# A bf16 copy of the output-projection weights in HBM, and 192 matmuls left out

**Trace summary.** One profiled execution on the slowest core, in us unless ns is written; L12 is line 12 of the kernel. 1 busy time (PEld: TensorE's weight loads), 2 busy tenths in 40 slices (PEclk: granted clock), 3 DMA queues, 4 the chain that ended last, 5 costly groups with the idle time before them and its releaser, 6 DMA issues.

```text
span 2292.4 us, 17595 instructions; the slowest of 8 cores (2259.1 to 2292.4 us)
## 1 busy us (share of the span) xinstructions
PE 1256.2 (55%) x5703; PEld 546.2 (24%) x5788; DVE 768.4 (34%) x1246; ACT 325.8 (14%) x437; POOL 154.1 (7%) x240
## 2 busy tenths in 40 slices
PE   1133679950464266265266306887554715997564
PEld 0011246620221122022022102332111302333221
DVE  3333332044221311411310257997982052000202
ACT  0012122210110211211210111221001011220001
POOL 1000000000011111011111100110110000000000
PEclk9996789975688689579678757998776957999897
DMA  1111275136354354245345333553443321222333
GB/s 20 28 55 46 84 174 137 19 87 198 28 55 64 50 56 71 44 46 71 63 42 64 59 53 112 161 164 131 159 157 99 110 78 37 65 65 76 102 111 107
DMA packets 178386, 191.92 MB, mean 84 GB/s; under 512 B 83717, under 2 KB 124678, under 8 KB 178231
## 3 DMA queue, kind: packets, MB, share of 16 engines
q1 hardware_dynamic: 79000, 130.68, 18.5%
q0 software_dynamic: 99296, 60.12, 18.2%
HBM read 204.70 MB, written 29.36 MB: 102 GB/s over the span
## 4 chain that ended last, share of the span: by engine, by line
PE 31%; DVE 25%; DMA 24%; issue 12%; ACT 6%; DVEq 1%; SPq 0%; POOL 0%; ACTq 0%; POOLq 0%
PE PBIG L235 9%; PE PC L235 9%; DMA AW<-wgT 6%; PE PA L235 6%; DMA WSLB<-scr_pj 6%; DMA WSLB<-woT 5%; PE PD L235 4%; DVE FSCR L527 3%; DVE FSC L531 3%; DMA XT<-wpjT 3%; ACT AZQ L244 3%; DVE ST L366 2%; DVE ST L364 2%; DVE ISCR L524 2%; DMA XT<-x 2%
## 5 line engine op out<-in xcount | busy, mean ns | idle before, releaser
L235 PE MATMUL PBIG<-WSLB,AV 128*128 128x512 bf16 x500 | 143.2, 409 | 172.9 <-DMA WSLB<-scr_pj 107.4
L364 DVE BATCH_NORM_STATS2 ST<-PBIG 128x6 f32<-128x512 f32 x16 | 11.1, 695 | 589.7 <-PE PBIG L232 589.7
L235 PE MATMUL PBIG<-IDENT,AZQ 128*128 128x128 bf16 x192 | 30.6, 296 | 266.4 <-DVE AZQ L914 132.1
L235 PE MATMUL PC<-AY,AW 128*128 128x512 bf16 x240 | 96.2, 560 | 138.4 <-DMA AW<-wgT 109.8
L235 PE MATMUL PBIG<-AY,AW 128*128 128x512 bf16 x690 | 157.6, 379 | 20.5 <-DVE AW L534 16.7
L748 DVE TENSOR_TENSOR AGT<-PA,GATEE 128x512 bf16<-128x512 f32 x64 | 44.3, 691 | 297.5 <-ACT GATEE L244 160.6
L489 DVE TENSOR_REDUCE MXP<-XT 128x1 f32<-128x1024 f32 x64 | 78.0, 1220 | 129.3 <-DMA XT<-wfcT 85.2
L235 PE MATMUL PBIG<-WSLB,AGT 128*128 128x512 bf16 x250 | 69.7, 401 | 87.6 <-DMA WSLB<-woT 82.8
L235 PEld LDWEIGHTS PBIG<-WSLB,AV 128*128 128x128 bf16 x512 | 44.2, 100 | 266.1 <-issue 236.1
L235 PE MATMUL PC<-QQ,QKK 128*128 128x128 bf16 x32 | 4.0, 306 | 180.5 <-ACT AZQ L244 113.5
L244 ACT ACT_TABLE_LOAD x15 | 19.2, 1283 | 535.5 <-DVE SA L1091 234.4
(11 more groups left out here) (234 smaller groups left out, 1959.8 us busy)
## 6 DMA issues: line engine op xcount, KB each, us to landing
XT<-wfcT SPq DMA_DIRECT2D x64, 512.0 KB, 4.3
XT<-wpjT SPq DMA_DIRECT2D x64, 512.0 KB, 3.4
WSLB<-scr_pj SPq DMA_DIRECT2D x96, 256.0 KB, 2.6
AW<-wgT POOLq DMA_DIRECT2D x64, 256.0 KB, 4.7
WSLB<-woT POOLq DMA_DIRECT2D x64, 256.0 KB, 3.9
XT<-x SPq DMA_DIRECT2D x16, 512.0 KB, 3.3
LKT<-scr_x SPq DMA_DIRECT2D x32, 256.0 KB, 3.2
scr_fc<-AW POOLq DMA_DIRECT2D x32, 256.0 KB, 2.3
```

The lines of the kernel that those rows point to most:

```text
L235: e.matmul(o, a, b, start=s1, stop=s2))
L364: s1 = vop(lambda e: e.bn_stats(out=ST6[:, 0:6], in_=src[:, 0:512]), deps=deps)
```

**Timings so far.**

| | before |
|---|---|
| time, median of 2 runs | 2323.28 us (2306.89 to 2339.68) |
| the profiled execution | 2293.92 us |
| its span, slowest core | 2292.4 us |
| TensorE matmul busy | 1256.2 us (55%) |
| VectorE busy | 768.4 us (34%) |
| ScalarE busy | 325.8 us (14%) |
| chain that ended last | TensorE 31%, VectorE 25%, DMA 24%, issue 12% |
| of it, loads of woT | 5% |
| of it, loads of scr_pj | 6% |
| a woT tile from issue to landing (median, 64 of them) | 3.9 us |
| a scr_pj tile from issue to landing (median, 96 of them) | 2.6 us |
| mean granted TensorE clock of this core | 0.817 |

**Computes.**

```python
x = x + _layernorm(_L0_attn_ref(_layernorm(x), ...))   # gated attention in groups of 64
x = x + _layernorm(_L0_ffn_ref(_layernorm(x), ...))    # FFN, 8-bit fake-quantised weights, LoRA
# inside _L0_attn_ref:
x = _ln(x, ln1_w, ln1_b)
qk = _silu(x @ Wqk.T + bqk)
v = _silu(x @ Wv.T + bv)
...                                  # four rotary heads out of qk
attn = jax.nn.relu(quad_att) ** 2
quad_out = jnp.einsum('bgij,bgje->bgie', attn, vg)
lin_kv = jnp.einsum('bgnd,bgne->bde', lk, vg) / n
lin_out = jnp.einsum('bgnd,bde->bgne', lq, lin_kv)
gate = _silu(x @ Wg.T + bg)
out = gate * (qo + lo)
out = out @ Wo.T + bo                # Wo: 2048 rows of 1024 as the kernel holds it (woT)
return _ln(out, ln2_w, ln2_b)
# inside _L0_ffn_ref:
scale = jnp.max(jnp.abs(w)) / qmax   # of W_fc and of W_proj
```

**Patch.** The matmuls that nothing reads are taken out. One DMA on GpSimd's queue, behind the loads of the V weights, copies woT to a new bf16 tensor in HBM, and each block's output projection loads its tiles from this copy, on SyncE's queue.

```diff
+    wo_bf = nc.dram_tensor("scr_wo", [E, D], BF16, kind="Internal").ap()
...
-        for _d in range(48):
-            ham_tok = mm(IDENT[:, :], COS[:, 0:512], PA[:, 0:512],
-                         True, True, inc=(_d == 47),
-                         deps=last(ld_id, tables_done) if _d == 0 else ())
     y_done = ev_tok
...
     v_done = last(*v_evs)
+    spill_wo = dma("gpsimd", wo_bf, woT, deps=(), ctr_name="lps")
...
-            deps = last(lkt_done, v_done, pcd_free[0], pcd_free[1], ev_tok,
-                        ham_tok)
+            deps = last(lkt_done, v_done, pcd_free[0], pcd_free[1], ev_tok)
...
             wb = Ei % 2
-            wo_ld = dma("gpsimd", WSLB[:, wb * 1024:(wb + 1) * 1024],
-                        woT[Ei * 128:(Ei + 1) * 128, :],
-                        deps=last(wo_prev[wb]), ctr_name="wol")
+            wo_ld = dma("sync", WSLB[:, wb * 1024:(wb + 1) * 1024],
+                        wo_bf[Ei * 128:(Ei + 1) * 128, :],
+                        deps=last(wo_prev[wb], spill_wo), ctr_name="wol")
```

**Predicted.** It took TensorE's waits for output projection tiles and the idle matmuls delaying the QK projection as lying on the path to the end. 45 + 9 - 2, about 52 us, 55 with the clock: 2266 us, range 2238 to 2288.

**After the run.** Faster: a run takes 3.1% less time than it did.

The changed kernel takes 2231.38 us (median of 11 runs), the kernel before 2304.96 us (median of 10); the ratio is 0.9692, with a 95% interval of 0.9666 to 0.9718, so 3.1% faster, some 71 us of the executions compared. The comparison leaves out executions over 1.5% above the quickest of their kernel, or in which one die runs longer at a lower clock; the 2339.68 us in the first table, 2.2% above 2289.34 us, is one of those, so 2323.28 us was too high a base.

The account below looks back on a forecast made before the run.

Parts of the forecast that it names:

- the gain of the output projection: Four output projection loops: bf16 tiles through SyncE gain 0.75 to 0.9 us each over 14 tiles, 42 to 50 us.
- the gain of the matmuls left out: Behind the last transposes: idle matmuls delay the QK projection 11.5 us; about 9 us reach the end through V.
- the 3 us added in case the clock stays up: Whole kernel: some more gain if the clock stays up, raising the sum from about 52 us to 55.
- the first three sets: Idle matmuls behind the first three transpose groups: they lie in idle time while VectorE normalises the next group.
- The copy's price: Copy of Wo behind the last V weight load: takes 30 to 60 us, mostly before wpjT's loads; costs 0 to 5.
- The rival, a slow copy that holds the gate weights back: GpSimd's queue: slow copy delays first gate block from 594 to about 670 us; some 2345 us; over 2% slower 0.04.

**Why the prediction fell short.**

The forecast was a fall of 57 us, from 2323.28 to 2266 us, with 2238 us as the lower end; 2231.38 us came. The base was too high and the gain of the output projection too small, and against these the gain of the matmuls left out did not come. That the forecast fall lies near the 60.0 us of the mean span is in part luck: 10 us too little in one term and 7 us too much in another (no run tells apart the 3 us added in case the clock stays up).

**The output projection: right mechanism, sized too small.** The forecast was that each of 14 tiles in each of four loops gains 0.75 to 0.9 us once it is read as bf16 through SyncE, 45 us in all. The loops gained 54.7 us of the 60.0 by which the mean span of the cores fell, and this is the main cause of the measured 3.1%: with the copy and the new loads alone, the idle matmuls kept, the kernel took 2230.74 and 2233.27 us in the executions compared, and the four loops take 151.3 us as they do after the whole change (151.2), against 205.9 before. Between the issues of a loop's third and sixteenth tile, a tile took 3.30 us before, as the forecast had it, and 2.39 after (means of the 32 loops on the 8 cores): 0.91 us gained, just above the band, because the upper of the two values taken from the model, the loop of the second FFN projection (2.4 to 2.55 us a tile), was too slow. These 13 steps give 11.9 of the 13.7 us that a loop gained; 0.5 us were gained ahead of them and 1.4 us behind them, up to the end of the last tile's matmuls, more than the one further tile in the forecast's 14. The model by a loop of the same form in the same trace was sound.

**Two causes in one load.** The forecast took the new load as one thing. With the bf16 copy read through GpSimd, the loops take 174.1 us in sum: 31.8 us come from the bf16 form, whose tile lands after some 2.9 us where the f32 tile with its cast took 3.8, and a further 22.9 us from SyncE's queue. There each pair of tiles is rid of 0.48 us in which GpSimd, already released, has not begun its DMA instruction, and a tile lands after 2.6 us. The Trainium skill, "DMA: Bandwidth & Descriptors", section "SWDGE vs HWDGE vs iDMA", says that a DMA that casts has to go through GpSimd and a plain one can go through SyncE. Here the copy pays the cast once and thereby opens the other queue. The Trainium skill, "DMA: Bandwidth & Descriptors", section "Specifications", gives GpSimd's path a first-byte latency of about 1 us and SyncE's about 0.6. The 0.3 us between the landings here go the same way, but they are counted from the start of the DMA instruction, which takes 0.54 us on GpSimd and 0.32 us on SyncE, so these runs do not show that latency by itself.

**The matmuls left out: 9 us forecast, none arrived.** The forecast was that the last of the four sets of matmuls holds the QK projection back, that some 9 us of this reach the end through the V projection, and that the first three sets lie in idle time and cost nothing either way. The step that failed was "reach the end through the V projection". The start of the QK projection did move by 9.9 us (278.8 to 268.9), its own length grew by 1.7 us at the lower clock (14.6 to 16.3, mean of the cores; 2 were forecast), and V ended 7.4 us earlier (462.4 to 455.0). The next stage, VectorE's pass over wpjT (its search for the largest value, one load after another), took all of it back: it grew from 82.3 to 89.4 us, and the first gate product came at 596.8 us against 596.7. The forecast stopped at V and treated the pass as a fixed length; it waits for loads, and their landing was never priced as something that could move. With the matmuls left out alone the kernel was 0.5% slower (1.0017 to 1.0083), not 9 us faster: 4.2 us reached the first gate product, and the four loops over woT, still f32, then took 10.0 us more. The runs also speak against the price of nothing for the first three sets. In the changed kernel with these three put back and the last left out, the first gate product came at 591.0 us and the kernel took 2219.19 us (median of 4); with the three left out as well it came at 596.8 us (592.5 to 597.6 in the other kernels without any set) and the kernel took 2231.38 us. So part of the forecast 9 us arrives when only the last set is left out (591.0 us beside 596.8 with all four), and leaving out the sets priced at nothing seems to take it back. The stages are from one profiled execution each.

**What stretched the pass stays open.** It is not the copy, nor where tensors lie with one more of them in HBM: with no copy at all it took 87.9 us, with the copy moved to the program's start 90.3, and with the copy and all the idle matmuls 81.6. It is not only the pass's start: with the matmuls put back behind the last group it started at 488.0 us and took 85.3, with them behind the first three groups it started at 480.1 us and took 85.2. All four kernels without any of the matmuls showed 88 to 90 us and both with all of them 82 us, one profiled execution each. What the traces do show is slower landings while the DMA engines are not full. Core 0, where the pass grew most (77.7 to 91.5 us), in the middle of it (columns: stretch, length, busy us and counts of TensorE, its weight loads, VectorE, ScalarE and GpSimd, granted clock, DMA share, GB/s), before:

```profile
530.00:545.00 15.00, 0.00 (x0) 0.00 (x0) 7.43 (x7) 0.00 (x0) 0.00 (x0) 0.50 0.63 210
```

and after:

```profile
530.00:545.00 15.00, 0.00 (x0) 0.00 (x0) 5.82 (x6) 0.00 (x0) 0.00 (x0) 0.50 0.55 183
```

No other engine works there; the rate falls from 210 to 183 GB/s while the DMA engines are less busy. The view of the loads of wpjT on core 0 from 470 us on says the same, before:

```profile
DMA to landing us min/median/max: 3.1/3.3/4.9
```

and after:

```profile
DMA to landing us min/median/max: 3.7/4.4/5.0
```

Neighbouring cores change together (in the kernel before, 77.7 and 77.3 us on cores 0 and 1, 88.0 and 86.1 on cores 2 and 3), which suggests something that two cores share; this is argued from the pairing and not shown by a run. The Trainium skill, "HBM Reference", section "Specifications (TRN2)", says that two cores of a pair share one HBM domain; the pairing in the traces agrees. The Trainium skill puts a core's share there at about 358 GB/s, and the rates here, 183 to 210 GB/s, are well under it, so this share does not explain the loss. How the two cores of a pair lie to each other in time can't be read from these traces, and no run tried it.

**The copy's price: 0 to 5 us forecast, none seen.** It took 43.6 us from its issue to the release of the next DMA on its queue (4.2 MB written, 96 GB/s, inside the estimate of 70 to 140), at 418 us where the DMA share had been 0.15, and landed before the loads of wpjT resumed. With the copy at the program's start the kernel took 2226.27 us, the same within the intervals. The rival, a slow copy that holds the gate weights back, did not come: the gate weights went out at 462.8 us, as before, over 100 us ahead of their use.

**The base.** The forecast subtracted 57 us from 2323.28 us, the median of two runs; ten runs give 2304.96, and later rounds 2292.76 (13) and 2292.59 (7). Of the profiled execution before, 2293.92 us, a fall of 57 us would have been 2237. A time with a spread of 33 us over two runs should have been read beside the profiled one, and the range centred lower.

**What to carry to other kernels.**

A weight that is read several times through a casting DMA is worth one copy in the form that the matmul wants, if a stretch with idle DMA engines precedes its first use; two fifths of the gain here came from a second effect, that a load without a cast can leave GpSimd's queue. Size such a change by a loop of the same shape in the same trace, and add what the first and the last tile of each loop gain. A gain of time ahead of a stage that waits for loads from HBM isn't a gain yet: follow it to the next point that every later stage depends on. And work that lies in idle time may still matter when it is taken out: take it out by itself before pricing it at nothing.

**What the runs showed of the hardware.**

The column of the granted clock does not always tell at which level TensorE ran. With the idle matmuls left out it stands at 1.00 (2.4 GHz) from 105 to 272 us, where TensorE is busy for 4.68 of 55, 4.69 of 40 and 7.03 of 62 us before 262 us. The matmuls say otherwise: three transposes take 0.48 us, as before the change with the column at 0.50 (1.2 GHz), and the first matmuls of the QK projection start 0.43 us apart until 272 us and 0.22 us apart from there on. The trace has its first record of the clock at 272.1 us; before the change, with the first sets of idle matmuls, at 154.8 us. The higher mean clock of the kernels without these sets (0.837 beside 0.82) is therefore no sign of faster matmuls.

In both kernels TensorE then idles, for the first V weights (12.28 us before, 12.91 after, on the profiled core), and the first eight V matmuls take 1.87 us, where eight of them take 1.05 us from 306.43 us on (after): the lower level, with a granted clock of 0.50 in 294 to 306 us after the change.

Loads of one size by one core in one stage, wpjT's 512 KB, landed after a median of 3.3 to 4.7 us depending on kernel and pair of cores, and the loads of woT after 3.80 or 4.16 us in kernels that differ only in 192 matmuls hundreds of us earlier; no run shows why. The bf16 tiles landed after 2.6 us (mean of the cores' medians) in every kernel that read them through SyncE.
